# SyncE's first weight refills, stores and x tiles in another order, and the next pair's x cast behind the second gate's silu

## The edit

Four things change. SyncE's first four rounds (chunks 0 to 3) become a written-out sequence, `first_keeps`, with the refills of the gate and up blocks in front of the stores and the down blocks directly behind the wait for the down sums. The x tiles 2 to 7 are no longer issued ahead of the first stores, but one behind each refill of chunks 8 to 11 and two behind the last of these. `keep` is split in three, with the same transfers. On ScalarE, in `two_groups`, the cast of the next pair's x stands behind `silu1(na)` and no longer in front of it.

```diff
+            def load_pair_tile(t):
+                sp.dma_start(acc[:, t], xT[t]).then_inc(pair_loaded[t // 2 - 1], 16)
+
+            def first_keeps():
+
+                sp.wait_ge(w0_lo_done, 4)
+                load_blocks(0, 4)
+                sp.wait_ge(w_lo_done, 1)
+                load_blocks(0, 5)
+                keep_gate(0, 0)
+                keep_down(0, 0)
+                sp.wait_ge(w_lo_done, 2)
+                load_blocks(0, 6)
+                sp.wait_ge(w1_lo_done, 2)
+                sp.wait_ge(d_sums, 4)
+                load_down(0, 4)
+                load_down(0, 5)
+                keep_gate(0, 1)
+                keep_down(0, 1)
+                sp.wait_ge(w_lo_done, 3)
+                load_blocks(0, 7)
+                keep_gate(0, 2)
+                keep_down(0, 2)
+                sp.wait_ge(d_lo_done, 1)
+                keep_sums(0, 0)
+                sp.wait_ge(d_sums, 8)
+                load_down(0, 6)
+                load_down(0, 7)
+                keep_gate(0, 3)
+                keep_down(0, 3)
+                sp.wait_ge(d_lo_done, 2)
+                keep_sums(0, 1)
...
-                if isinstance(n, int) and n in (0, 2, 4, 6):
+                if isinstance(n, int) and n in (4, 6):
                     sp.wait_ge(d_sums, 4 * (j + 1))
...
-            for t in range(2, TILES):
-                sp.dma_start(acc[:, t], xT[t]).then_inc(pair_loaded[t // 2 - 1], 16)
-            for k in range(CHUNKS):
+            first_keeps()
+            for k in range(SLOTS, CHUNKS):
                 keep(0, k)
-                ahead = k + SLOTS
-                load_blocks(ahead // CHUNKS, ahead % CHUNKS)
-                load_down(ahead // CHUNKS, ahead % CHUNKS)
+                load_blocks(1, k - SLOTS)
+                load_down(1, k - SLOTS)
+                load_pair_tile(k - SLOTS + 2)
+            for t in range(CHUNKS - SLOTS + 2, TILES):
+                load_pair_tile(t)
...
                 silu0(na, 2 * j)
                 if not opening:
                     form_hi_of(T3, 7, h_summed[T3], pc, pc - 1)
+                silu1(na)
                 next_x(g, e, 2 * j)
-                silu1(na)
                 seed(nb, 2 * j + 1)
```

More of the change, by code:

```diff
@@ L277, in load_x, with keep_gate @@
                 sp.dma_start(acc[:, t, c, :], xT[t, :, c, :]).then_inc(x_loaded[t][c], 16)
-            def keep(e, k):
-                n = group(0, e, k)
-                s, j = k % SLOTS, k // 2
-                if isinstance(n, int) and n in (0, 2, 4, 6):
[L283 to L289, removed]
+            def keep_gate(e, k):
+                s = k % SLOTS
                 for part, forms in enumerate((w_hi, w_lo)):
@@ L293, in keep, with keep_down @@
                     )
-                    first, last = (DA11, DA11) if k % 2 == 0 else (DA12, DA22)
+            def keep_down(e, k):
+                s, j = k % SLOTS, k // 2
+                first, last = (DA11, DA11) if k % 2 == 0 else (DA12, DA22)
+                for part, forms in enumerate((w_hi, w_lo)):
                     sp.dma_start(
@@ L297, in keep, with keep_sums @@
                     ).then_inc(kept_stored[s], 16)
+            def keep_sums(e, j):
+                for part, sums in enumerate((d_hi, d_lo)):
+                    sp.dma_start(kept_of(kept_down, e, j, part, DS1, DS4), sums[:, j % 2].bitcast(F32)).then_inc(
+                        sums_stored[j % 2], 16
+                    )
+            def load_pair_tile(t):
[28 more added lines that the diff above has]
+                keep_sums(0, 1)
+            def keep(e, k):
+                n = group(0, e, k)
+                s, j = k % SLOTS, k // 2
+                if isinstance(n, int) and n in (4, 6):
+                    sp.wait_ge(d_sums, 4 * (j + 1))
+                if k % 2 == 1:
+                    sp.wait_ge(d_lo_done, e * PAIRS + j + 1)
+                else:
+                    sp.wait_ge(w_lo_done, n)
+                keep_gate(e, k)
+                keep_down(e, k)
                 if isinstance(e, int) and e == EXPERTS - 1 and k == CHUNKS - 2:
@@ L303, in keep @@
                 if k % 2 == 1:
[L304 to L307, removed]
+                    keep_sums(e, j)
             def fetch_gate(e, k):
```

## The computation

```python
# x: (16, 256, 256); Wg, Wu: (8, 256, 1024); Wd: (8, 1024, 256); Sg, Su, Sd: the shared expert
g = einsum('bsd,edf->ebsf', h, Wg)
u = einsum('bsd,edf->ebsf', h, Wu)
expert_outs   = einsum('ebsf,efd->ebsd', silu(g) * u, Wd)
expert_output = einsum('be,ebsd->bsd', gating_probs, expert_outs)
shared = einsum('bsf,fd->bsd', silu(h @ Sg) * (h @ Su), Sd)
return x + (1.0 - sg) * expert_output + sg * shared
```

## Where the time went without the edit

| | before |
|---|---|
| time, median of 3 runs | 2113.91 us |
| time of the profiled execution | 2115.3 us |
| its span | 2113.5 us |
| TensorE matmul (PE) busy | 2097.8 us (99%) |
| GpSimd (POOL) busy | 1611.9 us (76%) |
| VectorE (DVE) busy | 1445.5 us (68%) |
| ScalarE (ACT) busy | 1301.9 us (62%) |
| DMA | 433.94 MB, mean 205 GB/s |
| granted TensorE clock, whole span | 0.998 |
| share of the chain that ended last | PE 97%, POOL 1%, DMA 1% |

### Its profile

One profiled execution on the slowest core, in us unless ns is written; L12 is line 12 of the kernel. 1 busy time (PEld: TensorE's weight loads), 2 busy tenths in 40 slices (PEclk: granted clock), 3 DMA queues, 4 the chain that ended last, 5 costly groups with the idle time before them and its releaser, 6 DMA issues.

```text
span 2113.5 us, 33962 instructions
## 1 busy us (share of the span) xinstructions
PE 2097.8 (99%) x9183; PEld 1719.3 (81%) x9183; DVE 1445.5 (68%) x2628; ACT 1301.9 (62%) x2335; POOL 1611.9 (76%) x1442
## 2 busy tenths in 40 slices
PE   7999999999999999999999999999999999999999
PEld 5888888888788888888888888888888888888887
DVE  6666666666666666666676666666667667666666
ACT  6777777777556555555556655555555555555555
POOL 6988877778388877777788887777777778777776
PEclk9999999999999999999999999999999999999999
DMA  6876767676554464454454455455455455545443
GB/s 241 300 247 223 253 224 251 223 251 218 204 208 172 195 228 175 190 208 180 184 209 187 179 209 208 177 208 195 172 205 205 172 198 209 194 190 208 179 185 142
DMA packets 122747, 433.94 MB, mean 205 GB/s; under 512 B 13760, under 2 KB 41792, under 8 KB 122688
## 3 DMA queue, kind: packets, MB, share of 16 engines
q1 hardware_dynamic: 122688, 433.32, 54.4%
HBM read 329.85 MB, written 103.28 MB: 205 GB/s over the span
## 4 chain that ended last, share of the span: by engine, by line
PE 97%; POOL 1%; DMA 1%; SPq 0%; DVE 0%; issue 0%; ACT 0%; DVEq 0%; ACTq 0%; POOLq 0%
PE chain_ps L638 15%; PE chain_ps L640 15%; PE chain_ps L639 14%; PE down_ps L638 8%; PE down_ps L640 8%; PE down_ps L639 8%; PE p_ps L638 6%; PE p_ps L640 6%; PE p_ps L639 6%; PE side_ps L640 4%; PE side_ps L639 4%; PE side_ps L638 4%; DMA w_raw<-w 1%; POOL w_raw L414 0%; POOL w_lo L409 0%
## 5 line engine op out<-in xcount | busy, mean ns | idle before, releaser
L409 POOL TENSOR_TENSOR h_forms<-h_t,h_forms 128x512 fp32r<-128x512 f32 x429 | 560.5, 1324 | 271.9 <-ACT h_forms L1039 271.9
L638 PE MATMUL chain_ps<-x_hi,gate_forms 128*128 128x512 f32 x1080 | 423.8, 392 | 0.9 <-DVE silu L1184 0.7
L640 PE MATMUL chain_ps<-x_hi,gate_forms 128*128 128x512 f32 x1080 | 421.3, 390 | 0.0
L639 PE MATMUL chain_ps<-x_lo,gate_forms 128*128 128x512 f32 x1080 | 420.9, 390 | 0.0
L409 POOL TENSOR_TENSOR h_t<-h_b,h_t 128x512 f32<-128x512 f32 x214 | 312.7, 1461 | 72.3 <-DVE h_b L1178 56.9
L1184 DVE TENSOR_TENSOR p_ps<-tap_p,chain_ps 128x512 f32<-128x512 f32 x216 | 150.4, 696 | 248.4 <-PE chain_ps L640 248.4
L1056 ACT COPY chain_ps<-chain_ps 128x512 f32<-128x512 f32 x216 | 123.1, 570 | 289.0 <-DVE h_a L1178 201.3
L1039 ACT CAST h_forms<-h_t 128x512 fp32r<-128x512 f32 x429 | 267.1, 623 | 15.1 <-POOL h_t L409 3.5
L409 POOL TENSOR_TENSOR w_lo<-w_raw,w_hi 128x1152 fp32r<-128x1152 f32 (+2 forms) x74 | 191.6, 2590 | 80.5 <-ACT w_hi L934 80.0
L638 PEld LDWEIGHTS chain_ps<-x_hi,gate_forms 128*128 128x128 f32 x1080 | 202.6, 188 | 57.1 <-ACT chain_ps L1056 7.5
L640 PEld LDWEIGHTS chain_ps<-x_hi,gate_forms 128*128 128x128 f32 x1080 | 202.8, 188 | 43.4
(11 more groups left out here) (114 smaller groups left out, 4881.7 us busy)
## 6 DMA issues: line engine op xcount, KB each, us to landing
gate_forms<-kept_gate SPq DMA_DIRECT2D x216, 896.0 KB, 7.4
down_forms<-kept_down SPq DMA_DIRECT2D x108, 896.0 KB, 4.6
kept_gate<-w_hi SPq DMA_DIRECT2D x72, 448.0 KB, 2.5
kept_gate<-w_lo SPq DMA_DIRECT2D x72, 448.0 KB, 3.0
w_raw<-w SPq DMA_DIRECT2D x72, 256.0 KB, 3.2
w_raw<-w SPq DMA_DIRECT2D x72, 128.0 KB, 2.9
kept_down<-d_hi SPq DMA_DIRECT2D x36, 256.0 KB, 2.9
kept_down<-d_lo SPq DMA_DIRECT2D x36, 256.0 KB, 2.9
```

The costliest lines, as they stand in the source:

```text
L409: return nc.gpsimd.tensor_tensor(dst, a, b, ALU.subtract)
L638: nc.tensor.matmul(bank, w_high, hi, start=start, stop=False, **on)
L639: nc.tensor.matmul(bank, w_high, lo, start=False, stop=False, **on)
L640: return nc.tensor.matmul(bank, w_low, hi, start=False, stop=stop, **on)
```

## A guess before measuring

TensorE, busy for 99% of the span, was taken to set the end, so only the opening could win: 1.2 us plus 5.8 us for the second gap with its half clock, 7.0 us, giving 2107.0 us, range 2105.8 to 2110.5 us.

## Timing with the edit

New time over old: 0.9963, so close to no change.

The changed kernel takes 2106.28 us (2105.44 to 2107.49, 7 runs) against 2114.23 us (2113.64 to 2115.64, 7 runs) of the kernel before, measured beside it. The ratio is 0.9963 with a 95% interval of 0.9953 to 0.9972: faster by 7.95 us.

The account below looks back on a forecast made before the run.

Parts of the forecast that it names:

- The opening's gaps close: Before 33.43 and 44.20 us: TensorE's idle gaps of 1.22 and 2.89 us both close, as casts end 3 to 5 us earlier.
- the four stores in front of it: SyncE's queue: the first refill is issued only at 25.96 us, behind four stores.
- The clock holds: Behind the second gap, half clock for some 6 us: without that gap the clock should hold.
- the second gap with its stretch at half clock: TensorE, 40 to 60 us: 63 matmuls where the next stretch holds 89, 5.8 us to win, gap included.
- the sum: Whole gain, all in the opening: 1.2 + 5.8 = 7.0 us.
- The x cast is worth nothing: ScalarE's moved x cast: lies in a stretch where TensorE doesn't wait, so nothing is counted for it.
- The x tiles as the way to lose: 45 to 80 us: six x tiles on busy DMA make chunks 9 to 12 late, costing about 8 us, about 2115 us.

## Looking back

### Why the prediction was right, and which step of it missed

2107.0 us was predicted and 2106.28 us measured. The main cause of the outcome is that SyncE, which issues in program order, held back the first refills of the weight slots behind stores and the waits in front of these. This starved GpSimd's sums and ScalarE's casts of chunks 4 and 5, and then TensorE. With the refills in front, and everything on ScalarE as before, the kernel took 2107.31 us against 2113.53 (ratio 0.997, interval 0.9959 to 0.9981): 6.2 of the 7.95 us won.

- **The opening's gaps close: right.** Idle of 1.22 and 2.89 us in front of TensorE, both behind ScalarE's copy of p1, is gone. GpSimd was forecast to start its sums at about 26.5 and 34 us and did at 26.77 and 34.44. The Trainium skill, page "DMA: Bandwidth & Descriptors", section "Anatomy of one DMA — SWDGE (gpsimd) path", says that DMA engines don't wait on semaphores and that any such wait is made on the issuing sequencer. The trace agrees: the refill was issued at 25.96 us behind SyncE's waits, and at 18.61 us once it stood in front of them.
- **What held the first refill: only half said.** The prediction named the four stores in front of it. Their issue took 2.0 us; about 5.3 of the 7.35 us are SyncE's wait for GpSimd's down sums in front of the first store, which ended at 23.89 us. The refill of the gate and up blocks doesn't need these sums.
- **Which part of SyncE's change does it: not split by the prediction, settled by runs.** By the runs the gain lies in the refills of the gate and up blocks, and by the gaps that close, in those of chunks 4 and 5. With the down blocks of chunks 5 and 7 and the stores of chunks 1 to 3 put back in their old order the time was 2106.31 us, and with the x tiles put back, 2106.52 us. The x tiles moved without the refills left gaps of 1.74 and 2.97 us and 2112.68 us. With chunk 4's refill alone in front a gap of 2.52 us was left, and 2109.08 us. Whether the earlier refills of chunks 6 and 7 add anything was not tried.
- **The clock holds: right, its price known only roughly.** The prediction took 5.8 us for the second gap with its stretch at half clock, from 63 matmuls where 89 were to be had. That is right for that execution, which took 2115.3 us with a mean granted clock of 0.998, but not for each: of 24 others of the same kernel four took 2114.70 to 2115.49 us with 0.998, sixteen 2113.07 to 2113.94 us with 0.999 and four 2112.37 to 2113.15 us with 1.000. In the trace with only ScalarE's order changed the gap was longer (3.15 us) and yet 68 matmuls ran from 40 to 60 us, because the clock was at half for a shorter time. So the sum was read from one of the dearest executions, which fits that the medians give the opening 6.2 us where 7.0 were counted, and the traces 7.3; the interval of the 6.2 us takes in 7.0 as well.
- **The x cast is worth nothing: wrong.** This is the step that failed. It was argued that TensorE does not wait in the stretches of pairs 1 and 2 where the casts of the next pair's x stand. It does wait, 14 times by up to 0.3 us for `h_a`, which VectorE makes from the second gate's silu, but only the weight-load rows show it: a matmul's row lasts 0.39 us while the next starts 0.23 us later, so that a delay under 0.16 us leaves no idle time between matmul rows. The cast of 0.6 us stood in front of the second gate's silu. That held back the product behind it and the copy of p1, once for each of the 14 casts. At one of them the starts of three matmuls around the wait lie 0.62 us apart, first to last, and 0.47 us with the cast moved. With only the cast moved the kernel took 2111.84 us against 2113.53 (ratio 0.9992, interval 0.9983 to 1.0001), and the part behind pair 0 is 1543.1 to 1544.1 us long in six traces with the cast behind silu and 1545.6 and 1545.7 us in two with it in front. Followed matmul by matmul, 1.7 us (only the cast moved) and 1.9 us (the whole change) are won in the two stretches that hold the casts. So 1.7 to 2 us are missing from the sum; the other 0.6 us of the 2.6 us between the traces before and after lie outside these stretches and have no cause shown.
- **The x tiles as the way to lose: didn't come about.** The prediction took the DMA engines for 0.98 busy where the six tiles now fall, 45 to 80 us; before, that held from 60 us on, and it was 0.73 from 40 to 60 us. The DMA share from 60 to 80 us did rise to 1.02, and GpSimd waited for loads three times between 58 and 75 us, 0.51, 1.63 and 0.64 us, but TensorE never.
- The two misses, an opening about 0.8 us dearer by the sum than by the medians and a cast counted at nothing, partly cancel. The forecast was nearer than its terms.

### What to carry to other kernels

On an engine that issues DMAs in program order, put the loads that free a starving chain ahead of stores nobody waits for, and ahead of the waits that only those stores need, and look first at the load whose consumer shows idle time released by DMA. An engine at 99% can still be held up many times by a tenth of a microsecond: read the weight-load waits as well as the matmul waits before counting a move on another engine at nothing. Compare the length of each stage between two traces at a wait that both have; it separates small gains that the total's interval hides. And price a slow stretch from more than one execution: here the one that was traced was among the dearest.

### What the runs showed of the hardware

The cost of the clock behind the same gap differed from run to run. These are the stretches around the second gap, in the kernel before and then with only ScalarE's order changed (columns as above; the clock stands third from the end):

```profile
42.00:44.00 2.00, 0.00 (x0) 0.00 (x0) 0.31 (x1) 2.00 (x5) 1.26 (x1) 0.84 0.68 188
44.00:45.00 1.00, 0.80 (x2) 0.71 (x3) 1.00 (x3) 0.64 (x2) 1.00 (x1) 0.50 0.00 0
...
49.00:50.00 1.00, 1.00 (x4) 0.75 (x3) 0.41 (x2) 0.83 (x2) 0.92 (x3) 0.50 1.06 412
50.00:51.00 1.00, 1.00 (x6) 0.82 (x5) 0.90 (x3) 0.93 (x2) 0.17 (x1) 0.91 1.00 363
```

```profile
42.00:44.00 2.00, 0.00 (x0) 0.00 (x0) 0.00 (x0) 2.00 (x5) 0.91 (x1) 1.00 0.71 206
44.00:45.00 1.00, 0.45 (x2) 0.34 (x3) 0.95 (x2) 0.99 (x3) 1.00 (x1) 0.89 0.01 2
...
48.00:49.00 1.00, 1.00 (x5) 0.83 (x4) 0.54 (x2) 0.63 (x1) 0.92 (x3) 0.91 0.99 386
49.00:50.00 1.00, 1.00 (x6) 0.83 (x5) 0.89 (x2) 0.77 (x2) 1.00 (x3) 1.00 1.00 379
```

Before, the clock falls to 0.50 (1.2 GHz) while TensorE is still idle and is back at about 50.2 us; TensorE works 6.0 us at half. With the cast moved it falls after 44.55, when TensorE is at work again, and is back at about 48.2 us; 3.4 us at half. By the matmul counts from 40 to 60 us (63 and 68, against 90 at full clock, at 20/90 us each, less the gap) the clock cost 3.1 and 1.7 us. The Trainium skill, page "TensorE: Matmul & The Clock Gate", section "Terms", puts the penalty at the throttled time times one less the granted ratio; by it 6.0 and 3.4 us at half cost 3.0 and 1.7 us, and the traces agree. In the traces the clock stayed at full speed behind gaps of 1.07 to 1.74 us and the one of 2.52 us, and behind those of 2.89, 2.97 and 3.15 us it was at half for a time. This is one trace of each kernel and no limit: five of ten executions of the kernel with the gap of 2.52 us had a mean granted clock of 0.999, while all 24 of the four kernels without a gap there had 1.000.
